# Preparing the shared weights of an expert layer in eight pieces beside sixteen batches, and loading the first token columns quarter by quarter

## The chip, the cores and the metric

The kernel runs on one core of one Trainium2 chip. A core has five engines with their own instruction streams: PE (TensorE) multiplies matrices, DVE (VectorE) and ACT (ScalarE) work elementwise, POOL (GpSimd) is a slower general engine that here also issues indirect DMAs, and SP (SyncE) issues plain DMAs. They wait for each other through semaphores. The metric is the device time of one execution, in microseconds (us).

## The reference, cut to what matters

```
H = x @ W.T + (x @ A[idx].T) @ Bm[idx].T * s[idx]    # 16 batches of 256 tokens, 512 wide: "conditioning"
scores = softmax(H @ gate_w.T)                       # 64 experts, top 6, weights normalised
buf[e, pos] = H[token]                               # at most CAP tokens for each expert
y = sum over the token's experts of w * (silu(buf @ w_gate) * (buf @ w_up)) @ w_down
out = x + y + (silu(H @ sh_gate.T) * (H @ sh_up.T)) @ sh_down.T      # shared expert, 704 wide
```

All is float32. The kernel gets that precision from two parts of each operand: `hi`, the number rounded to TensorE's fast 32-bit format (a copy into an fp32r tile), and `lo = x - hi`. `split_mm` (L104 to 109) makes three multiplications of each product: hi*hi, hi*lo, lo*hi.

## The kernel before, in words

The program has three stages, one behind the other.

1. **Batches** (`over_batches`, L242). Each engine runs `slot(b)` for b = 0 to 15; 1 to 12 are a loop over pairs, 13 to 15 are written out (`left` says how many batches are still to come). In a slot PE multiplies the batch by W (24 multiplications, for each half i of the tokens all four k quarters of the 512 inputs) and by the adapters (6), transposes H (8), places the tokens of batch b-1 (`place`, L736), starts the adapters of batch b+1 (12), and multiplies by the gate (16). ACT copies H and its transpose out of PSUM, splits x of b+2, and takes the exponentials. DVE does the routing: `place(b-1)` (first instruction L544), `publish(b-1)`, `adapters(b+1)`, `route(b)` (L562 to L588, in it the split of x of b+2, L509). It is a chain of some 25 small dependent instructions; its last one (L588) makes `m_ready`, for which PE's `place` (L738) waits in the next slot. PE's `place` in turn releases DVE's L544.
2. **Groups** (`over_groups`): 8 groups of 512 tokens go through the shared expert. H comes back transposed from DRAM into `ht_raw`, and is split into `hth` (ACT, `columns_hi`) and `htl` (DVE, `columns_lo`, L595). These three tiles are the tiles of the conditioning weights, `wt_raw`, `wth`, `wtl`, under new names, so nothing can be written there until PE is through with W.
3. **Experts**: gather, two multiplications, scatter with addition, for some 220 tiles of tokens.

The shared expert's weights lie in `wh` and `wl` (hi and lo, 4352 columns each). Before, POOL prepares them at its start: seven pieces (four of 1408 columns, three of 1024), each loaded by POOL's own queue into one of two halves of `sh_raw` and then copied (L377) and subtracted (L379) on POOL. Only then does POOL begin the scatters of the routing table (`scatter`, L396: 12 indirect DMAs for each batch). PE waits for all pieces (L848) ahead of the groups.

Order is that of the code on each engine; there is no scheduler. In slot 15 ACT splits the first columns (L474) behind its copies of H, and DVE (L595) behind `place(14)` and `publish(14)` and ahead of `route(15)`.

Of the kernel before, what the change touches and what calls it, by code (L numbers as in the profile page):

```python
# [4 lines left out]
P = 128  # L5
TOK, D = 4096, 512
# [15 lines left out]
LD = WROW // NLD  # L22
GU0, DN0 = 0, KD * 2 * F
# [14 lines left out]
def moe_kernel(nc, xT, xn, WT, AT, BT, scal, idx, gwT, cst, pad, shg, shd, wE, out):  # L38
# [12 lines left out]
    with top:  # L51
# [60 lines left out]
        with ExitStack() as ctx:  # L112
# [4 lines left out]
            sh_raw = w_raw[:, 0:4 * FS].rearrange("p (a n) -> p a n", a=2)  # L117
# [105 lines left out]
            sh_hi, sh_lo, picked = sem("sh_hi"), sem("sh_lo"), sem("picked")  # L223
            htr_loaded, hth_ready, htl_ready = sem("htr_loaded"), sem("hth_ready"), sem("htl_ready")
            sgu_done, ssilu_done, sm_ready, smh_ready, sml_ready = (sem("sgu_done"), sem("ssilu_done"), sem("sm_ready"),
                                                                    sem("smh_ready"), sem("sml_ready"))
            up_moved = sem("up_moved")
# [6 lines left out]
            shared_pieces = []  # L234
            for k in range(KD):
                shared_pieces.append((shgh[:, k, :], shgl[:, k, :], sh_raw[:, k % 2, :], shg[:, k * 2 * FS:(k + 1) * 2 * FS]))
            for n, (f, m) in enumerate(((0, 2), (2, 2), (4, 2))):
                shared_pieces.append((shdh[:, f:f + m, :].rearrange("p f d -> p (f d)"),
                                      shdl[:, f:f + m, :].rearrange("p f d -> p (f d)"),
                                      sh_raw[:, n % 2, 0:m * D], shd[:, f:f + m, :].rearrange("p f d -> p (f d)")))  # L240
# [22 lines left out]
            with nc.Block() as block:  # L263
                @block.sync
                def _(sp):
# [52 lines left out]
                    def group(n, first, last):  # L318
                        for i in range(4):
# [8 lines left out]
                            if i == 0 and not last:  # L328

                                sp.wait_ge(htl_ready, n + 1)  # L330
                                sp.dma_start(ht_raw[:], HT_d[n + 1]).then_inc(htr_loaded, 16)
# [30 lines left out]
                def _(pool):  # L362
                    def load_shared(n):
                        _, _, dst, src = shared_pieces[n]
                        pool.dma_start(dst, src).then_inc(shared_loaded, 16)


                    pool.wait_ge(cst_ready, 1)
                    load_shared(0)
                    for n, (hi, lo, piece, _) in enumerate(shared_pieces):  # L370

                        pool.wait_ge(shared_loaded, 16 * (n + 1))
                        if n + 1 < len(shared_pieces):
                            if n >= 1:
                                pool.wait_ge(sh_lo, n)
                            load_shared(n + 1)
# [40 lines left out]
                def _(act):  # L417
# [27 lines left out]
                    def slot(b, par, first, left):  # L445
                        for i in range(2):
# [10 lines left out]
                        if left == 0:  # L457

                            columns_hi(0, True)
# [722 lines left out]
```

## Time and profile before

| | us |
|---|---|
| median of 3 runs | 2170.68 (2169.0 to 2171.16) |
| the profiled execution | 2167.37 |
| its span | 2165.3 |

| engine | busy us | share of the span |
|---|---|---|
| PE | 2102.9 | 97% |
| DVE | 1189.2 | 55% |
| ACT | 811.6 | 37% |
| POOL | 925.4 | 43% |

The batches end and the groups begin at about 223 us of the span, and the experts begin at about 619 us. The shares are means over stages that have different limits: DVE is busy for 55% of the whole span but for 110.43 of 131.03 us in the steady part of the batches. What moves only the first stage has to be read there.

### The profile page before, as it was taken

Reading aid. Unit: us, or ns where it says so; the run is one execution under the profiler, and the core shown is the slowest. Engines: PE = TensorE matmul, PEld = TensorE weight load, DVE = VectorE, ACT = ScalarE, POOL = GpSimd, SP = SyncE. Lnnn points to the kernel's source line nnn. Section 1 sums busy time; section 2 is a strip of 40 time slices with the busy share of each in tenths; the row PEclk is TensorE's granted clock in tenths of the full one; section 3 lists DMA queues with packets and bytes.
Section 4 is the critical chain, followed back from the end, with each engine's and each line's share of the span. In section 5 each row is a group of like instructions: output and inputs, shape, how many; then the busy total and the mean of one; then the engine's idle time right before and its main releaser. Section 6 shows DMA issues by size and latency. Waiting matters only on the chain.

```text
span 2165.3 us, 49628 instructions
## 1 busy us (share of the span) xinstructions
PE 2102.9 (97%) x11667; PEld 1863.3 (86%) x11668; DVE 1189.2 (55%) x2327; ACT 811.6 (37%) x1701; POOL 925.4 (43%) x1152
## 2 busy tenths in 40 slices
PE   7899999999979999999999999999999999999996
PEld 6788777777769999999999999899999999999996
DVE  6888532222245555555655555555555656555653
ACT  3343211111124344444444434444444444444442
POOL 5777771000023444444444444444444444444444
PEclk8999999999989999999999999999999999999998
DMA  6343222111256677767777766777667767777764
GB/s 222 118 143 120 88 70 87 58 58 58 90 146 155 158 176 175 168 160 188 172 171 178 172 149 160 167 173 190 162 166 184 179 168 182 170 172 176 180 141 73
DMA packets 122966, 320.52 MB, mean 148 GB/s; under 512 B 20545, under 2 KB 29505, under 8 KB 121730
## 3 DMA queue, kind: packets, MB, share of 16 engines
q0 software_dynamic: 57696, 122.92, 30.1%
q1 hardware_dynamic: 65250, 197.35, 28.7%
q8 instruction: 11, 0.18, 0.0%
q14 instruction: 9, 0.07, 0.0%
HBM read 234.54 MB, written 86.18 MB: 148 GB/s over the span
## 4 chain that ended last, share of the span: by engine, by line
PE 66%; DMA 4%; issue 1%; POOLq 0%; POOL 0%; DVE 0%; ACT 0%; DVEq 0%
PE o_ps L107 7%; PE o_ps L109 7%; PE o_ps L108 7%; PE g_ps L107 7%; PE g_ps L109 6%; PE u_ps L109 6%; PE u_ps L108 6%; PE g_ps L108 6%; PE u_ps L107 6%; PE xt_ps L1074 5%; PE ht_ps L1101 3%; DMA xg<-H_rows,idxc 3%; DMA out_dram<-eo,idxd 1%; POOLq L870 0%; POOL out_dram L941 0%
## 5 line engine op out<-in xcount | busy, mean ns | idle before, releaser
L941 POOL DMA_INDIRECT out_dram<-eo,idxd x224 | 361.2, 1613 | 281.8 <-DVE eo L1030 186.1
L914 POOL DMA_INDIRECT xg<-H_rows,idxc x224 | 227.8, 1017 | 510.2 <-PE xt_ps L1074 259.0
L1030 DVE TENSOR_SCALAR eo<-o_ps,wT 128x512 f32 (+1 forms) x223 | 167.4, 751 | 395.6 <-DMA out_dram<-eo,idxd 200.4
L1036 DVE TENSOR_TENSOR wl<-w_raw,wh x512 | 343.9, 714 | 6.8 <-ACT wh L988 6.3
L107 PE MATMUL g_ps<-wh,xgh 128*128 128x352 f32 x892 | 307.3, 344 | 2.5 <-DVE xgl L1016 1.8
L988 ACT CAST wh<-w_raw x512 | 302.8, 645 | 9.4 <-DMA w_raw<-wE_dram 7.4
L107 PE MATMUL o_ps<-wh,hh 128*128 128x512 f32 (+1 forms) x669 | 285.5, 427 | 11.2 <-DVE hl L1049 11.2
L109 PE MATMUL g_ps<-wh,xgl 128*128 128x352 f32 x892 | 288.8, 324 | 0.0
L109 PE MATMUL u_ps<-wh,xgl 128*128 128x352 f32 x892 | 288.6, 324 | 0.0
L108 PE MATMUL u_ps<-wl,xgh 128*128 128x352 f32 x892 | 288.6, 323 | 0.0
L108 PE MATMUL g_ps<-wl,xgh 128*128 128x352 f32 x892 | 288.5, 323 | 0.0
L107 PE MATMUL u_ps<-wh,xgh 128*128 128x352 f32 x892 | 287.7, 322 | 0.0
L992 ACT ACTIVATE gs<-g_ps 128x352 f32<-128x352 f32 x223 | 103.4, 464 | 438.6 <-PE u_ps L109 438.6
L109 PE MATMUL o_ps<-wh,hl 128*128 128x512 f32 (+1 forms) x669 | 264.9, 396 | 0.0
L108 PE MATMUL o_ps<-wl,hh 128*128 128x512 f32 (+1 forms) x669 | 264.5, 395 | 0.0
L1041 DVE TENSOR_TENSOR hm<-gs,u_ps 128x352 f32<-128x352 f32 x223 | 116.0, 520 | 237.4 <-ACT gs L992 236.7
L997 ACT CAST hh<-ht_ps 128x256 fp32r<-128x256 f32 x223 | 83.0, 372 | 422.4 <-PE ht_ps L1101 422.4
L396 POOL DMA_INDIRECT slot_token<-pair_now,scI_now x192 | 204.7, 1066 | 67.9 <-issue 54.9
L107 PEld LDWEIGHTS g_ps<-wh,xgh 128*128 128x128 f32 x892 | 168.2, 189 | 7.8 <-issue 6.5
L108 PEld LDWEIGHTS g_ps<-wl,xgh 128*128 128x128 f32 x892 | 168.9, 189 | 0.0
L109 PEld LDWEIGHTS g_ps<-wh,xgl 128*128 128x128 f32 x892 | 168.4, 189 | 0.0
L107 PEld LDWEIGHTS u_ps<-wh,xgh 128*128 128x128 f32 x892 | 168.2, 189 | 0.0
(209 smaller groups left out, 3734.2 us busy)
## 6 DMA issues: line engine op xcount, KB each, us to landing
w_raw<-wE_dram SPq DMA_DIRECT2D x256, 544.0 KB
xraw<-xT_dram SPq DMA_DIRECT2D x16, 512.0 KB
H_rows<-H_s SPq DMA_DIRECT2D x16, 512.0 KB
H_cols<-HT_s SPq DMA_DIRECT2D x16, 512.0 KB, 4.0
wt_raw<-H_cols SPq DMA_DIRECT2D x8, 1024.0 KB
xraw<-xn_dram SPq DMA_DIRECT2D x32, 256.0 KB, 2.7
out_dram<-xraw SPq DMA_DIRECT2D x32, 256.0 KB, 2.0
out_dram<-eo,idxd POOLq DMA_INDIRECT x226, 4.9
```

Of the source, the lines that this page charges most:

```text
L107: nc.tensor.matmul(out_, lh, rh, start=first, stop=False)
L108: nc.tensor.matmul(out_, lh, rl, start=False, stop=False)
L109: return nc.tensor.matmul(out_, ll, rh, start=False, stop=last)
L396: pool.indirect_dma_start(out=slot_d, out_offset=bass.IndirectOffsetOnAxis(ap=scI_now[par][:, n:n + 1], axis=0), in_=pair_now[par][:, i, k ...
L914: pool.indirect_dma_start(out=xg[:], out_offset=None, in_=H_d, in_offset=bass.IndirectOffsetOnAxis(ap=idxc[par][:], axis=0)).then_inc(xg_l ...
L941: pool.indirect_dma_start(out=out, out_offset=bass.IndirectOffsetOnAxis(ap=idxd[par][:], axis=0), in_=eo[:, par * D:(par + 1) * D], in_off ...
L988: act.copy(wh16[:, q % (2 * NCH), :], raw16[:, q % (2 * NCH), :]).then_inc(wh_ready, 1)
L992: act.activation(gs[:], g_ps[:, 0:F], ACT.Silu).then_inc(silu_done, 1)
L1030: dve.tensor_scalar(eo[:, bass.ds((g & 1) * D, D)], o_ps[:], wT[:, bass.ds(col, 1)], None, ALU.mult).then_inc(eo_ready, 1)
L1036: dve.tensor_tensor(wl16[:, q % (2 * NCH), :], raw16[:, q % (2 * NCH), :], wh16[:, q % (2 * NCH), :], ALU.subtract).then_inc(wl_ready, 1)
L1041: dve.tensor_tensor(hm[:], gs[:], u_ps[:, 0:F], ALU.mult).then_inc(hm_ready, 1)
L1074: last = nc.tensor.transpose(xt_ps[:, k * P:(k + 1) * P], xg[:, k * P:(k + 1) * P], ident[:])
```

## The change

- **Shared weights.** POOL no longer prepares them. They lie in DRAM as one array `shw` of eight pieces of 1088 columns. SP loads piece i between the two stores and loads of a pair of batches, once DVE is through with the piece before (`sh_lo`); there is one buffer. ACT copies hi of piece i at the end of slot 2i+1 and DVE subtracts lo at the end of its slot 2i+1; the eighth piece stands behind slot 14, and its load behind SP's loop. POOL begins with the scatters.
- **Slot 15.** PE multiplies by W k by k, both halves for a k, and raises `wt_free` after each k. ACT copies the quarters of `hth` at the start of slot 15, each when its `wt_free` is there, and DVE subtracts the quarters of `htl` ahead of `place(14)`. The counts of `hth_ready` and `htl_ready` start from 4 in place of 1.

```diff
@@ over_batches
-            def over_batches(eng, slot):
+            def over_batches(eng, slot, piece=lambda n: None):
                 slot(0, 0, True, 2)
                 with eng.Fori(0, BATCH // 2 - 2) as i:
                     slot(2 * i + 1, 1, False, 2)
+                    piece(i)
                     slot(2 * i + 2, 0, False, 2)
                 slot(BATCH - 3, 1, False, 2)
+                piece(BATCH // 2 - 2)
                 slot(BATCH - 2, 0, False, 1)
+                piece(BATCH // 2 - 1)
                 slot(BATCH - 1, 1, False, 0)
@@ sync
-                    with sp.Fori(0, BATCH // 2 - 1) as i:
+                    def load_shared(n, first=False):
+                        if not first:
+                            sp.wait_ge(sh_lo, n)
+                        sp.dma_start(sh_raw, shw[n]).then_inc(shared_loaded, 16)
+                    def pair_of_batches(i, first=False):
                         load(2 * i + 2, 0)
                         store(2 * i, 0, i)
+                        load_shared(i, first)
                         load(2 * i + 3, 1)
                         store(2 * i + 1, 1, i)
+                    pair_of_batches(0, True)
+                    with sp.Fori(1, BATCH // 2 - 1) as i:
+                        pair_of_batches(i)
+                    load_shared(NSH - 1)
...
@@ gpsimd
-                    pool.wait_ge(cst_ready, 1)
-                    load_shared(0)
-                    for n, (hi, lo, piece, _) in enumerate(shared_pieces):
...
-                        pool.tensor_copy(hi, piece).then_inc(sh_hi, 1)
-                        pool.wait_ge(sh_hi, n + 1)
-                        pool.tensor_tensor(lo, piece, hi, ALU.subtract).then_inc(sh_lo, 1)
@@ scalar
                     def slot(b, par, first, left):
+                        if left == 0:
+                            act.wait_ge(htr_loaded, 16)
+                            for k in range(KD):
+                                act.wait_ge(wt_free, k + 1)
+                                act.copy(hth[:, k, :], ht_raw[:, k, :]).then_inc(hth_ready, 1)
...
-                        if left == 0:
-                            columns_hi(0, True)
...
+                    def shared_hi(n):
+                        act.wait_ge(shared_loaded, (n + 1) * 16)
+                        act.copy(shh[:, n, :], sh_raw).then_inc(sh_hi, 1)
@@ vector
+                        if left == 0:
+                            for k in range(KD):
+                                dve.wait_ge(hth_ready, k + 1)
+                                dve.tensor_tensor(htl[:, k, :], ht_raw[:, k, :], hth[:, k, :], ALU.subtract).then_inc(htl_ready, 1)
                         if not first:
                             place(b - 1, 1 - par, base)
                             publish(b - 1, 1 - par, base)
-                        if left == 0:
-                            columns_lo(0)
-                        else:
+                        if left != 0:
                             adapters(b + 1)
                         route(b, par, base, left)
...
+                    def shared_lo(n):
+                        dve.wait_ge(sh_hi, n + 1)
+                        dve.tensor_tensor(shl[:, n, :], sh_raw, shh[:, n, :], ALU.subtract).then_inc(sh_lo, 1)
@@ tensor, slot
+                        for i, k in [(i, k) for k in range(KD) for i in range(2)] if left == 0 else \
+                                [(i, k) for i in range(2) for k in range(KD)]:
...
+                            if left == 0 and i == 1:
+                                done.then_inc(wt_free, 1)
```

On DVE, at the end of `slot(2i+1)` and the start of `slot(2i+2)` in the loop, stands before:

```order
L76 REGISTER_ALU
L587 TENSOR_TENSOR acc<-acc,M 128x64
L76 REGISTER_ALU
L588 TENSOR_TENSOR acc<-acc,M 128x64
L544 TENSOR_TENSOR w_raw<-hot,pos_ps 128x768
L76 ISA
```

and now (line numbers are those of the changed file; L586 was L588, L542 was L544):

```order
L78 REGISTER_ALU
L586 TENSOR_TENSOR acc<-acc,M 128x64
L611 REGISTER_ALU
L612 ISA
L612 TENSOR_TENSOR wl<-w_raw,wh 128x1088
L542 TENSOR_TENSOR w_raw<-hot,pos_ps 128x768
L78 ISA
```

The subtraction of 1088 columns, L612, has come in between the last instruction of the routing and the first one of `place`.

On DVE from the last instruction of `route(14)` on, before:

```order
L588 TENSOR_TENSOR acc<-acc,M 128x64
L544 TENSOR_TENSOR w_raw<-hot,pos_ps 128x768
L545 TENSOR_REDUCE pos<-w_raw 128x12
L546 SCALAR_TENSOR_TENSOR dst<-pos,base 128x12
L547 TENSOR_SCALAR over<-pos 128x12
L548 TENSOR_TENSOR sc<-over,dst 128x12
L552 TENSOR_SCALAR tokf<-tokf 128x2
L554 COPY pair<-tokf 128x12
L555 COPY pair<-w 128x12
L556 CAST scI<-sc 128x12
L595 TENSOR_TENSOR wtl<-wt_raw,wth 128x2048
L562 TENSOR_REDUCE nm<-lg_ps 128x2
```

and now (L601 is the quarters of `htl`; L554 was L556):

```order
L612 TENSOR_TENSOR wl<-w_raw,wh 128x1088
L601 TENSOR_TENSOR wtl<-wt_raw,wth 128x512 x4
L542 TENSOR_TENSOR w_raw<-hot,pos_ps 128x768
L543 TENSOR_REDUCE pos<-w_raw 128x12
L544 SCALAR_TENSOR_TENSOR dst<-pos,base 128x12
L545 TENSOR_SCALAR over<-pos 128x12
L546 TENSOR_TENSOR sc<-over,dst 128x12
L550 TENSOR_SCALAR tokf<-tokf 128x2
L552 COPY pair<-tokf 128x12
L553 COPY pair<-w 128x12
L554 CAST scI<-sc 128x12
L560 TENSOR_REDUCE nm<-lg_ps 128x2
```

The eighth piece and four subtractions of 512 columns stand ahead of `place`, and the one of 2048 columns behind `publish` is gone.

On SP behind the loop over pairs, before (the H_rows and H_cols rows are the stores of batches 14 and 15, wt_raw is the load of the first columns):

```order
L294 COMPARE_AND_BRANCH
L301 DMA wt_raw<-H_cols 128x2048
L284 DMA H_rows<-H_s 128x2x512
L286 DMA H_cols<-HT_s 512x1x256
L284 DMA H_rows<-H_s 128x2x512
L286 DMA H_cols<-HT_s 512x1x256
```

and now:

```order
L307 COMPARE_AND_BRANCH
L297 DMA w_raw<-shw_dram 128x1088
L312 DMA wt_raw<-H_cols 128x2048
L283 DMA H_rows<-H_s 128x2x512
L285 DMA H_cols<-HT_s 512x1x256
L283 DMA H_rows<-H_s 128x2x512
L285 DMA H_cols<-HT_s 512x1x256
```

The load of the eighth piece, which waits for DVE's seventh subtraction, stands ahead of the load of the first columns and of both stores.

## Rows read from the trace of the kernel before

**Rows 1.** Timeline of PE, batches 14, 15, first group (start, length, idle before).
```profile
205.03 0.20 PE L739 MATMUL pos_ps<-M,tri 128*128 128x64 bf16 x1 [0.34 <-DVE acc L588]
...
216.76 0.19 PE L739 MATMUL pos_ps<-M,tri 128*128 128x64 bf16 x1
...
216.90 2.00 PE L783 MATMUL lg_ps<-gw,HT_s 128*128 128x64 f32 x16
222.78 0.76 PE L107 MATMUL H_ps<-wth,wh 128*128 128x512 f32 x1 [3.88 <-DVE wtl L595]
223.34 0.63 PE L108 MATMUL H_ps<-wtl,wh 128*128 128x512 f32 x1
223.77 0.63 PE L109 MATMUL H_ps<-wth,wl 128*128 128x512 f32 x1
...
228.64 0.39 PE L109 MATMUL HT_ps<-wth,wl 128*128 128x512 f32 x1
228.87 0.40 PE L107 MATMUL HT_ps<-wth,wh 128*128 128x512 f32 x1
```

**Rows 2.** Timeline of PE, batches 1 to 3.
```profile
30.61 1.25 PE L773 MATMUL HT_ps<-ident,H_s 128*128 128x128 f32 x8
38.86 0.23 PE L739 MATMUL pos_ps<-M,tri 128*128 128x64 bf16 x1 [7.00 <-DVE acc L588]
...
53.41 1.27 PE L773 MATMUL HT_ps<-ident,H_s 128*128 128x128 f32 x8
60.26 0.23 PE L739 MATMUL pos_ps<-M,tri 128*128 128x64 bf16 x1 [5.57 <-DVE acc L588]
...
73.91 0.19 PE L739 MATMUL pos_ps<-M,tri 128*128 128x64 bf16 x1
```

**Rows 3.** Batches 4 to 13 (start:end, length, PE, PEld, DVE, ACT, POOL, granted clock).
```profile
74.00:205.03 131.03, 130.01 (x771) 107.61 (x769) 110.43 (x330) 53.94 (x123) 98.76 (x107) 1.00 0.43 137
```

**Rows 4.** Timeline of DVE, batches 1 to 5.
```profile
39.30 0.95 DVE L544 TENSOR_TENSOR w_raw<-hot,pos_ps 128x768 f32<-128x768 f32 x1 [0.49 <-PE pos_ps L740]
...
41.27 3.03 DVE L546 SCALAR_TENSOR_TENSOR dst<-pos,base 128x12 f32<-128x12 f32 x1
...
74.22 0.96 DVE L544 TENSOR_TENSOR w_raw<-hot,pos_ps 128x768 f32<-128x768 f32 x1 [1.05 <-PE pos_ps L740]
...
99.96 0.17 DVE L546 SCALAR_TENSOR_TENSOR dst<-pos,base 128x12 f32<-128x12 f32 x1
```

**Rows 5.** Timeline of DVE, batches 14 and 15.
```profile
205.36 0.95 DVE L544 TENSOR_TENSOR w_raw<-hot,pos_ps 128x768 f32<-128x768 f32 x1 [0.38 <-PE pos_ps L740]
...
216.04 0.19 DVE L588 TENSOR_TENSOR acc<-acc,M 128x64 bf16<-128x64 bf16 x1
...
220.34 2.29 DVE L595 TENSOR_TENSOR wtl<-wt_raw,wth 128x2048 fp32r<-128x2048 f32 x1
...
229.62 0.19 DVE L588 TENSOR_TENSOR acc<-acc,M 128x64 bf16<-128x64 bf16 x1
```

**Rows 6.** DVE by line, 74 to 205 us (count, busy, mean, idle before).
```profile
L509 DVE TENSOR_TENSOR sml<-xraw,smh 128x1024 fp32r<-128x1024 f32 x11 | 13.3, 1213 | 0.0
L544 DVE TENSOR_TENSOR w_raw<-hot,pos_ps 128x768 f32<-128x768 f32 x11 | 10.5, 954 | 5.1 <-PE pos_ps L740 5.1
```

**Rows 7.** Timeline of POOL, the same stretch.
```profile
41.10 3.18 POOL L379 TENSOR_TENSOR wl<-w_raw,wh 128x1408 fp32r<-128x1408 f32 x1
...
57.24 0.22 POOL L389 COPY scI_now<-scI 128x12 int32<-128x12 int32 x1
```

**Rows 8.** Timeline of ACT at the start, weight quarters.
```profile
8.27 2.18 ACT L425 CAST wth<-wt_raw 128x512 fp32r<-128x512 f32 x4 [1.72 <-DMA wt_raw<-WT_dram]
```

**Rows 9.** Page of the profile, POOL's scatters (busy, mean ns, idle before).
```profile
L396 POOL DMA_INDIRECT slot_token<-pair_now,scI_now x192 | 204.7, 1066 | 67.9 <-issue 54.9
```

**Rows 10.** DMA issues (engine, count, KB, us to landing).
```profile
wt_raw<-WT_dram SPq DMA_DIRECT2D x1, 1024.0 KB, 6.5
```

**Rows 11.** Timeline of DVE at the start, the four weight quarters.
```profile
8.92 2.50 DVE L514 TENSOR_TENSOR wtl<-wt_raw,wth 128x512 fp32r<-128x512 f32 x4 [1.11 <-ACT wth L425]
```

More of the change, by code:

```diff
@@ L22 @@
 LD = WROW // NLD
+NSH = 8
+SHP = 2 * WROW // NSH
 GU0, DN0 = 0, KD * 2 * F
@@ L35, with moe_kernel @@
 NF = 2
-def moe_kernel(nc, xT, xn, WT, AT, BT, scal, idx, gwT, cst, pad, shg, shd, wE, out):
+def moe_kernel(nc, xT, xn, WT, AT, BT, scal, idx, gwT, cst, pad, shw, wE, out):
     f32, f32r, bf16, i32, u32 = (mybir.dt.float32, mybir.dt.float32r, mybir.dt.bfloat16,
@@ L223, in moe_kernel @@
             sh_hi, sh_lo, picked = sem("sh_hi"), sem("sh_lo"), sem("picked")
+            shh, shl = (t[:].rearrange("p (n c) -> p n c", c=SHP) for t in (wh, wl))
             htr_loaded, hth_ready, htl_ready = sem("htr_loaded"), sem("hth_ready"), sem("htl_ready")
@@ L226, in moe_kernel @@
                                                                     sem("smh_ready"), sem("sml_ready"))
-            up_moved = sem("up_moved")
+            up_moved, wt_free = sem("up_moved"), sem("wt_free")
             so_done, y_done, x_res = sem("so_done"), sem("y_done"), sem("x_res")
             HALF = FSC[5][1]
[L234 to L240, printed above, removed]
-            def over_batches(eng, slot):
+            def over_batches(eng, slot, piece=lambda n: None):
                 slot(0, 0, True, 2)
@@ L468, in slot, with columns_hi @@
                                            accum_out=S[:, i:i + 1]).then_inc(exp_done, 1)
-                    def columns_hi(n, first):
+                    def columns_hi(n):
                         act.wait_ge(htr_loaded, 16 * (n + 1))
-                        if not first:
-                            act.wait_ge(sgu_done, 6 * n)
+                        act.wait_ge(sgu_done, 6 * n)
                         act.copy(hth[:], ht_raw[:]).then_inc(hth_ready, 1)
@@ L493, in group @@
                         else:
-                            columns_hi(n + 1, False)
-                    over_batches(act, slot)
+                            columns_hi(n + 1)
+                    def shared_hi(n):
+                        act.wait_ge(shared_loaded, (n + 1) * 16)
+                        act.copy(shh[:, n, :], sh_raw).then_inc(sh_hi, 1)
+                    over_batches(act, slot, shared_hi)
                     act.wait_ge(h_stored, 16 * BATCH)
@@ L754, in slot @@
                     def slot(b, par, first, left):
-                        for i in range(2):
-                            for k in range(KD):
-                                if first and i == 0:
-                                    pe.wait_ge(w_lo, k + 2)
-                                split_mm(H_ps[i][:], xh[par][:, k, i * P:(i + 1) * P], xl[par][:, k, i * P:(i + 1) * P],
-                                         wth[:, k, :], wtl[:, k, :], k == 0, False)
+                        for i, k in [(i, k) for k in range(KD) for i in range(2)] if left == 0 else \
+                                [(i, k) for i in range(2) for k in range(KD)]:
+                            if first and i == 0:
+                                pe.wait_ge(w_lo, k + 2)
+                            done = split_mm(H_ps[i][:], xh[par][:, k, i * P:(i + 1) * P], xl[par][:, k, i * P:(i + 1) * P],
+                                            wth[:, k, :], wtl[:, k, :], k == 0, False)
+                            if left == 0 and i == 1:
+                                done.then_inc(wt_free, 1)
                         if first:
@@ L846, in _ @@
                     over_batches(pe, slot)
[L848 removed]
+                    pe.wait_ge(sh_lo, NSH)
                     over_groups(pe, group)
```

26 lines of the change are left out of this document (9 added, 17 removed).

## The prediction

> **What bounds the kernel now.** I read the busy shares, the waits of PE, the timelines of PE, DVE and POOL in the first stage, and last the hand-over from batches to groups. PE is busy for 97% of the span, so a gain must be a wait of PE's that goes, or a stretch at its low clock. In the groups PE has no waits and its work is the same afterwards, so I follow everything to one moment: the first multiplication of the first group, at 222.78 us [rows 1]. What it gains the end gains.
>
> Ahead of it PE stands still in two places. In batches 1 and 2 it waits for `m_ready` ahead of `place`, 7.00 and 5.57 us, and then runs slowly for a while [rows 2]. At the hand-over it waits 3.88 us for the low part of the first columns, and then starts 0.43 us apart in place of 0.23 [rows 1]: two widths of 512 at the two levels of its clock, 1.2 and 2.4 GHz.
>
> Between them, from 74 to 205 us, PE is busy for 130.01 of 131.03 us at a granted clock of 1.00 and DVE for 110.43 [rows 3]. DVE's 84% looks like room, but there is hardly any: the rest is mostly the hand-on from one small dependent instruction to the next. From one L544 to the next eleven batches take (205.36 - 74.22)/11 = 11.92 us [rows 4, 5]. DVE's only idle time worth naming in them is ahead of L544, 5.1 us over 11, which is 0.46 each [rows 6]; so its chain runs 11.46. PE needs 216.76 - 205.03 = 11.73 us from `place` to `place` when it does not wait [rows 1]. The two are within some per cent of each other, and what is put on DVE in this stage is nearly all paid.
>
> **The early stretch.** PE is ready for `place(0)` when its transposes end, at 30.61 + 1.25 = 31.86 [rows 2]. Why is DVE late? At 41.27 its L546, on 12 columns, takes 3.03 us; the same instruction at 99.96 takes 0.17 [rows 4]. POOL's subtraction of a shared piece runs from 41.10 to 44.28 [rows 7], and DVE's instruction ends with it. The Trainium skill, page "SBUF — State Buffer", section "Who interferes with whom", says that a DVE instruction with two SBUF inputs and a GpSimd instruction that reads SBUF exclude each other for the whole instruction. By that rule, the trace agrees (3.03 against 3.18 us).
>
> The seven pieces go, and with them this. L544 of batch 1 then comes some 0.4 us after PE is ready, at 32.25 in place of 39.30: 7.05 us. The two batches from there to 74.22 take 34.92 us and should take 2 * 11.92 = 23.84: 11.08 us. Together 18.1 us. POOL's scatters begin earlier than 57.24 [rows 7]; they run beside the steady batches already, so their price is in the 11.92.
>
> **What the pieces cost.** Eight copies on ACT: ACT is busy for 53.94 of 131.03 us [rows 3] and has the exponentials behind it and nothing due before H of the next batch is done; one copy of 1088 columns, at the rate of the quarters (2.18/4 for 512) [rows 8] some 1.2 us, is hidden there; behind it stand the copies of H, for which ACT waits on PE. So nothing; if the cover failed, 1.2 us a pair.
>
> Eight subtractions on DVE. 1024 columns take 1.213 us [rows 6]; 1088 take 1.29, and as the next instruction is issued a little before the end, I count 1.25. The subtraction follows `m_ready`, so PE's `place` and the way back run behind it and the 0.46 us of idle time are used up: 0.79 net. PE takes part of it as a wait of about 1 us ahead of `place` in each second batch. Seven pieces lie between batch 1's L544 and batch 14's: 5.5 us. Bounds for one: nothing, if it all fits in waits, and 1.5, if it uses no idle time and is held up by POOL's small copies (0.22) [rows 7]. I take 0.79, since rows 6 give both terms. Early stretch less pieces: 12.6 us, and L544 of batch 14 at 192.8.
>
> The plain reading of the same section would have these subtractions shut out by POOL's DMA work as well, since it says that GpSimd's port pair is also DVE's second one; a scatter's instruction takes 1.07 us [rows 9], so seven would cost up to 7.5 us more. Rows 6 speak against it: eleven subtractions with two SBUF inputs ran among the scatters at a mean of 1213 ns.
>
> Eight loads on SP's queue: each waits for DVE's subtraction of the piece before, and behind it stand the load of an x that is split only in the next batch, and the next batch's store, so that a wait of a microsecond or two has most of a batch (11.9 us) in hand. Nothing. The eighth is different: the load of the first columns and the stores of batch 14 stand behind it, and can go out only at 193, when the loop's last subtraction is done. A load of 1024 KB landed after 6.5 us with others around it [rows 10], so the columns are there at about 200. ACT's quarters (2.18 us) [rows 8] are done at 202 to 203. DVE comes to them only at 204.9 (below): some 2 us of cover.
>
> **The hand-over.** Before, from L544 of batch 14 to the first group it takes 222.78 - 205.36 = 17.42 us: the chain of batch 14 to 216.23 (10.87), then `place`, `publish`, and L595 from 220.34 to 222.63, and 0.15 to PE [rows 5, 1]. After: 10.87, the eighth piece 1.25, four subtractions of 512 columns 2.50 [rows 11], and 0.15, which is 14.77: 2.65 us less. PE's gate multiplications end 2.14 us after `place(14)` [rows 1], that is 13.0 after L544, so 1.75 us of waiting are left of 3.88. What is late next is DVE's program order, not W: `wt_free` comes at PE's pace, four quarters of about 1.4 us from the start of slot 15, long before DVE is there.
>
> Does the clock hold over 1.75 us? It fell after 7.00, 5.57 and 3.88 us and held after 0.34 [rows 2, 1]. No row lies between. 1.75 is a little nearer to 0.34, so I take that it holds: twelve multiplications at 0.23 in place of 0.43 us are 2.4 us. Bounds: 0 and 2.4. In the first group DVE is through with `route(15)` some 4 us later against the group's start than before (`place`, `publish` and the routing, 229.81 - 216.23 - 2.29 = 11.3 us, now begin when the group does, and end 10.5 to 11.3 us into it; before 7.0). PE needs the first `sm_ready` after two blocks of 24 multiplications, 11.1 us, so I allow 0.3 us of wait there, inside the rounding.
>
> **The sum.** 18.1 - 5.5 + 2.65 + 2.4 = 17.6 us, from 2167.37 of the profiled execution to 2149.8. The median of the runs is 3.3 above the profiled one, so 2153.1. Its own range is 2149 to 2158: the clock at the hand-over (-2.4) and pieces at 1.1 in place of 0.79 (-2.2).
>
> **Rivals.**
> 1. *The quarters bring nothing.* If the load of the first columns lands late, ACT's quarters and copies of H slide, and PE stands at the hand-over for 3.9 us as before, with the low clock: only 12.6 us are left, 2158.1. For it: the load now waits for DVE, and stands behind 1088 columns and ahead of two stores in one queue. Against: the 2 us of cover. 0.15.
> 2. *The early stretch is only half POOL's doing.* Batches 1 to 3 then save 9 in place of 18.1: 2162.2. For it: scatters now run in these batches too. Against: the 3.03 that ends with POOL's instruction, and batches among scatters at 11.92. 0.07.
> 3. *Pieces cost nothing*, since PE and not DVE sets the pace: 5.5 us more, 2147.6. Against: PE's need is 11.73 where 11.92 are taken. 0.08.
> 4. *Slower: PE's clock falls behind each piece.* PE now waits about 1 us ahead of `place` seven times. If each wait drops the clock as the 5.57 did, a batch from `place` to `place` takes 73.91 - 60.26 = 13.65, and as after 7.00, 53.41 + 1.27 - 38.86 = 15.8 [rows 2], in place of DVE's 11.84. That is 1.8 to 4.0 for each piece, 13 to 28 us; with the clock low at the hand-over too, 2155.5 + 20 = 2175.5 in the middle. It decides from 2.8 us a piece on. For it: no row shows a wait of 1 us. Against: PE is otherwise busy without a gap. 0.05.
>
> **Chances.** The forecast 0.65, the rivals 0.15, 0.07, 0.08 and 0.05. Less than 0.2% (4.3 us) is about what a measurement of this kernel can't tell from none. Faster 0.92, the same 0.03 (rivals 2 and 4 at their mild ends), slower 0.05. Range 2147.5 to 2161: it reaches to rival 3 and past rival 1.
>
> **What would show it.** POOL's first scatter before 40 us. The `place` waits of 7.00 and 5.57 gone, L546 at 0.17 everywhere, and in their place seven waits of PE of 0.8 to 1.2 us, every second batch, with a clock of 1.00. L544 of batch 14 at about 193, pairs of batches of 24.6 us against 23.8. DVE's four quarters back to back, right behind the eighth piece, and not waiting for ACT; PE's wait ahead of the first group at 1.5 to 2.0 us with starts 0.23 apart. The groups and experts as long as before. I would be wrong if a piece costs over 1.5 us, if new waits appear for x or H's stores behind SP's load, or if the first group gains a wait for `sm_ready` of more than a microsecond.

## The result and the profile after

The changed kernel takes 2154.15 us (median of 5 runs, 2151.62 to 2160.53), the one before 2169.0 us on the same chip (5 runs, 2164.23 to 2171.16): a ratio of 0.9941, with a 95% interval of 0.993 to 0.9953. That is faster by 0.6%, and inside the predicted range. The profiled execution of the changed kernel took 2153.87 us, span 2152.1; the one before 2167.37, span 2165.3. So 13.5 us went in the profiled pair, where the working had 17.6. The median was forecast at 2153.1 with an offset of 3.3 us between median and profiled run, and that offset was not there this time (0.3). That the median came out within 1.1 us of the forecast is largely luck: this error cancelled most of the other, and it is the other that has to be explained.

The early stretch first. The timelines of PE and of DVE, batches 1 to 3, answer to [rows 2, 4] (start, length, idle before and what ended it):
```profile
30.87 0.19 PE L743 MATMUL pos_ps<-M,tri 128*128 128x64 bf16 x1
...
43.12 0.20 PE L743 MATMUL pos_ps<-M,tri 128*128 128x64 bf16 x1 [0.37 <-DVE acc L586]
...
55.81 0.20 PE L743 MATMUL pos_ps<-M,tri 128*128 128x64 bf16 x1 [0.70 <-DVE acc L586]
```
```profile
31.19 0.96 DVE L542 TENSOR_TENSOR w_raw<-hot,pos_ps 128x768 f32<-128x768 f32 x1 [1.03 <-PE pos_ps L744]
...
33.16 0.17 DVE L544 SCALAR_TENSOR_TENSOR dst<-pos,base 128x12 f32<-128x12 f32 x1
...
43.10 1.29 DVE L612 TENSOR_TENSOR wl<-w_raw,wh 128x1088 f32 x1
44.31 0.95 DVE L542 TENSOR_TENSOR w_raw<-hot,pos_ps 128x768 f32<-128x768 f32 x1
...
56.14 0.95 DVE L542 TENSOR_TENSOR w_raw<-hot,pos_ps 128x768 f32<-128x768 f32 x1 [0.39 <-PE pos_ps L744]
```
The waits of 7.00 and 5.57 us are gone, the small instruction (L546 before, L544 now) takes 0.17 in place of 3.03 us, and batch 3 is placed at 56.14 in place of 74.22. A batch without a piece takes 56.14 - 44.31 = 11.83 us, one with a piece 44.31 - 31.19 = 13.12. POOL, whose first entry in [rows 7] was a subtraction, starts with the scatters:
```profile
36.70 1.30 POOL L389 DMA_INDIRECT slot_token<-pair_now,scI_now  x1 [0.98 <-POOL pair_now L383]
```
The steady stretch, 74 to 191 us, as in [rows 3] (start:end, length, PE, PEld, DVE, ACT, POOL, granted clock, DMA share, GB/s):
```profile
74.00:191.00 117.00, 113.24 (x666) 92.83 (x665) 100.73 (x294) 51.16 (x108) 89.26 (x93) 1.00 0.43 139
```
DVE has gone from 84% to 86% of the stretch and PE from 99% to 97%: the pace is now DVE's. PE's waits from 20 to 209 us (us in total, times, longest):
```profile
PE pos_ps L743 <- DVE acc L586: 4.2, 7, 0.7
PE HT_ps L780 <- ACT H_s L448: 4.0, 1, 4.0
```
The first row holds six of the seven expected waits, 0.50 to 0.70 us each, and one of 0.37 (at 43.12) that comes before any piece; the seventh fell into the wait of the second row. They are shorter than forecast. The second row was not forecast: PE stands for 4.0 us in the middle of batch 15, ahead of its transposes. The timelines there answer to [rows 5, 1], in the order SP's queue, ACT, DVE, PE:
```profile
191.44 0.34 SPq L297 DMA_DIRECT2D w_raw<-shw_dram  x1
191.84 1.73 SPq L312 DMA_DIRECT2D wt_raw<-H_cols  x1
193.61 0.43 SPq L283 DMA_DIRECT2D H_rows<-H_s  x1
```
```profile
201.43 2.18 ACT L443 CAST wth<-wt_raw 128x512 fp32r<-128x512 f32 x4 [4.07 <-DMA wt_raw<-H_cols]
204.17 1.07 ACT L448 COPY H_s<-H_ps 128x512 f32<-128x512 f32 x2 [0.56 <-DMA H_rows<-H_s]
```
```profile
203.60 2.49 DVE L601 TENSOR_TENSOR wtl<-wt_raw,wth 128x512 fp32r<-128x512 f32 x4
```
```profile
200.44 0.39 PE L111 MATMUL H_ps<-bth,xal 128*128 128x512 f32 x1
204.80 1.97 PE L780 MATMUL HT_ps<-ident,H_s 128*128 128x128 f32 x8 [3.98 <-ACT H_s L448]
...
206.80 3.66 PE L790 MATMUL lg_ps<-gw,HT_s 128*128 128x64 f32 x16
210.21 0.77 PE L109 MATMUL H_ps<-wth,wh 128*128 128x512 f32 x1
```
Reading upwards: PE waits for ACT's copy of H of batch 15; ACT does its four quarters first, and they wait for the first columns; these were issued at 191.84 and landed 9.6 us later. Even after the quarters, ACT's H copy waits 0.56 us for the store of batch 14 out of the same buffer, which stood behind that load in SP's queue. PE then takes its transposes and the gate at the low clock (3.66 us for sixteen that take 2.00 at full clock [rows 1]). DVE's quarters, as forecast, wait for nobody; the wait is only no longer ahead of the first group, it is ahead of the transposes.

Where the 13.5 us come from. Executions differ by up to 3.3 us in when the first batch gets going (SP's first store of H stands at 18.18 to 21.45 in the traces here; their first loads land at different times, and before the change POOL's first copy comes only at 21.38), so I count from that store. Its row before and after:
```profile
19.80 0.43 SPq L284 DMA_DIRECT2D H_rows<-H_s  x1
```
```profile
18.83 0.41 SPq L283 DMA_DIRECT2D H_rows<-H_s  x1
```
Three marks, counted from it: DVE's first instruction of `place` in slot 14 ("batch 14 placed" below, after the slot; the tokens it places are those of batch 13), the first multiplication of the first group, and the thirteenth, which takes the low clock's cost in.

| from the first store, us | batch 14 placed | group, first | group, thirteenth |
|---|---|---|---|
| before | 185.56 | 202.98 | 208.24 |
| changed | 172.50 | 191.38 | 195.67 |
| saved | 13.06 | 11.60 | 12.57 |

With the first store 0.97 us earlier that is 13.5 us, and the first expert's multiplication is 13.3 us earlier (605.94 for 619.23). From there to the end both take 1546 us. The forecast for the three marks was 12.6, then 15.25, then 17.6.

### The profile page after: what moved, and what is told of

It is laid out like the page before. It is cut to its first block, busy times and chain, and to the rows that moved or that the text cites. A ratio compares the mean times of both kernels' runs of the same rounds, so it can differ in the third digit from the quotient of the medians.

```text
span 2152.1 us, 49650 instructions
## 1 busy us (share of the span) xinstructions
PE 2100.2 (98%) x11667; PEld 1858.5 (86%) x11668; DVE 1181.2 (55%) x2338; ACT 819.7 (38%) x1712; POOL 894.6 (42%) x1131
## 4 chain that ended last, share of the span: by engine, by line
PE 66%; DMA 4%; issue 1%; POOLq 0%; POOL 0%; DVE 0%; DVEq 0%; ACT 0%
PE o_ps L109 7%; PE o_ps L111 7%; PE o_ps L110 7%; PE g_ps L109 7%; PE u_ps L111 6%; PE g_ps L111 6%; PE g_ps L110 6%; PE u_ps L110 6%; PE u_ps L109 6%; PE xt_ps L1081 4%; PE ht_ps L1108 3%; DMA out_dram<-eo,idxd 2%; DMA xg<-H_rows,idxc 2%; POOLq L877 0%; DVE xgl L1023 0%
```

## Experiments

All were run beside the kernel before on the same chip. Each is the changed kernel with one edit, unless it says otherwise.

**SP's queue.** The load of the eighth piece goes behind the load of the first columns and the stores of batch 14, which don't need it.
```
                     sp.wait_ge(ht_stored, 16 * (BATCH - 2))
-                    load_shared(NSH - 1)
                     sp.dma_start(ht_raw[:], HT_d[0]).then_inc(htr_loaded, 16)
                     store(BATCH - 2, 0, NG - 1)
+                    load_shared(NSH - 1)
                     store(BATCH - 1, 1, NG - 1)
```


> The changed kernel, with SP's load of the eighth piece behind the load of the first columns and the stores of batch 14. Theory (the queue order delays the hand-over): in the changed kernel ACT's copy of H in batch 15 starts at 204.17 us, released by the store of batch 14, and PE stands 3.98 us ahead of its transposes. With the order turned, that wait goes, DVE's four quarters (203.60 to 206.09) are last, the first group starts at about 206.2 in place of 210.21, with starts 0.23 us apart: 4 to 5 us less than the changed kernel, 2149. Rival (the DMA engines are simply full at that time): the wait stays within a microsecond of 3.98 and the time within 1 us of the changed kernel's.

Measured: 2154.7 us (2153.5 to 2156.47, 4 runs), ratio 0.9937 [0.992, 0.9954], where 2149 was expected. Timeline of ACT, then PE:
```profile
197.88 2.19 ACT L443 CAST wth<-wt_raw 128x512 fp32r<-128x512 f32 x4
200.15 1.29 ACT L448 COPY H_s<-H_ps 128x512 f32<-128x512 f32 x2
```
```profile
200.79 1.36 PE L780 MATMUL HT_ps<-ident,H_s 128*128 128x128 f32 x8
202.56 0.20 PE L743 MATMUL pos_ps<-M,tri 128*128 128x64 bf16 x1 [0.41 <-DVE acc L586]
...
206.26 0.48 PE L109 MATMUL H_ps<-wth,wh 128*128 128x512 f32 x1 [1.59 <-DVE wtl L601]
206.57 0.40 PE L110 MATMUL H_ps<-wtl,wh 128*128 128x512 f32 x1
206.81 0.58 PE L111 MATMUL H_ps<-wth,wl 128*128 128x512 f32 x1
207.18 0.63 PE L109 MATMUL H_ps<-wth,wh 128*128 128x512 f32 x1
```
ACT's quarters wait for nothing, PE's wait ahead of the transposes is gone, and what stands is the forecast's own hand-over: batch 14 placed to first group 206.26 - 191.30 = 14.96 us (forecast 14.77, with the queue as it was 18.88), and a wait of 1.59 us ahead of the group (forecast 1.75). So the late load was the cause of the 4 us at the hand-over. The load of the first columns went out at 181.7 and landed after 6.3 us, not 9.6. The last rows also refute a step of the forecast, and what this run itself was expected to show (starts 0.23 apart): the clock did not hold over 1.59 us. The first two multiplications take 0.48 and 0.40 us, the fourth 0.63, and from 207.18 to 210.17 they start 0.43 apart.

The total did not show the 4 us: it is 0.6 us above the changed kernel's 2154.15, and the runs of either scatter by more than that. So both were run again, this one twice, as the same programs.

> The changed kernel itself, to be compared with the two others of this call. Theory: first group at 210.2 within 1 us, PE's wait for H's copy in batch 15 at 3 to 5 us in this profile too, experts' stage (first gate multiplication to the end) within 1545 to 1553 us. Rival (the late store of batch 14 was an accident of one profile): that wait under 1 us and the first group at 206 to 207.

> The kernel with only SP's order turned, again, beside the changed kernel on the same chip. Theory: its first group starts 4 us earlier (206.26 against 210.21), and the 6.5 us that it lost in the experts' stage in its one profile are scatter between runs, so that over five rounds its median is 3 to 4 us below the changed kernel's. Rival (an earlier start costs something in the experts' stage, so that the time is given back): medians within 1.5 us, and again 4 us or more longer in the experts' stage.

Measured: changed 2155.85 us (2154.54 to 2160.3, 5 runs), ratio 0.9955 [0.994, 0.9969]; SP's order 2153.89 (2150.74 to 2156.82, 5 runs), 0.9938 [0.9923, 0.9954], and the third time (with its expectation below) 2153.19. The intervals overlap; by totals alone this is not settled. Up to the marks it is: the thirteenth multiplication, counted from the first store, stood at 195.67 and 193.96 in the changed kernel, and at 191.91, 191.90 and 191.94 with SP's order. That is 2.1 to 3.8 us, and the spread of the changed kernel is that of the load's landing (ACT waited 4.07 us for it in one trace, 3.10 in the other, and PE then 3.98 and 2.67 us ahead of its transposes, where 3 to 5 had been expected again). The first group of the changed kernel stood at 210.21 and 208.33, with SP's order at 206.26, 205.79 and 206.17.

Whether the end gains these 2 to 4 us is open. From the first expert's multiplication to the end the changed kernel took 1546.2 and 1549.6 us, SP's order 1552.6, 1550.5 and 1549.3. That is the rival named before the second run (the earlier start is given back later, by 4 us or more): against the first trace of the changed kernel it holds (3.1 to 6.4 us), but the pair run side by side differs by 0.8 us only. The medians of that pair differ by 2.0 us in favour of SP's order, between the 1.5 of the rival and the 3 to 4 of the theory. No run separates the two.

**The hand-over alone:** the kernel before, with the last batch k by k and the quarters, and POOL's pieces as they were.

> The kernel before, with only the second part of the change (k by k in batch 15, quarters on ACT and DVE, quarters ahead of place). POOL still prepares the pieces. Theory: the load of the first columns goes out early as before, DVE's chain of batch 14 ends at 216.2, four quarters end at 218.7, the first group starts at 218.9 in place of 222.78 and at the full clock: 3.9 + 2.4 = 6.3 us less than before, 2161 profiled. Rival (the quarters bring nothing by themselves, since DVE's place and routing only move behind the group and PE waits for sm_ready there): within 1 us of before.

Measured: 2161.95 us (2159.02 to 2163.46, 7 runs), 0.997 [0.9959, 0.9982]. Timeline of ACT, then PE:
```profile
209.66 0.62 ACT L450 CAST wth<-wt_raw 128x512 fp32r<-128x512 f32 x1
210.99 0.62 ACT L450 CAST wth<-wt_raw 128x512 fp32r<-128x512 f32 x1 [0.71 <-PE H_ps L109]
```
```profile
216.45 2.00 PE L788 MATMUL lg_ps<-gw,HT_s 128*128 128x64 f32 x16
218.34 0.47 PE L107 MATMUL H_ps<-wth,wh 128*128 128x512 f32 x1
```
With nothing of pieces in the queue, the columns are there long before and each quarter follows PE (1.3 to 1.4 us apart, as the prediction had it for `wt_free`). PE has no wait at the hand-over and keeps its clock (the early waits are there as before): the thirteenth multiplication at 201.79 from the first store, 6.45 us better than before. That is the 3.88 us of waiting and the low clock's 2.4 together (6.3 was expected), and it agrees with the total (0.3%, 6.5 us).

**The pieces alone:** the changed kernel with the hand-over as it was.

> The changed kernel with the hand-over of before: the pieces on ACT and DVE, the columns split whole behind H's copies on ACT and behind publish on DVE. Theory: the early stretch gives 18.1 us, seven pieces take back 5 (0.7 each as measured), and the late load and stores cost at the hand-over: first group at about 212, with a low clock, 10 to 11 us less than before. Rival (most of the gain is the hand-over): under 6 us less than before.

Measured: 2161.19 us (2153.66 to 2164.81, 10 runs), 0.9965 [0.9951, 0.9979]. Batch 14 is placed at 172.58 from the first store, as in the changed kernel, and the thirteenth multiplication stands at 196.76. ACT's H copy waits here too:
```profile
205.55 1.07 ACT L443 COPY H_s<-H_ps 128x512 f32<-128x512 f32 x2 [5.49 <-DMA H_rows<-H_s]
```
It waits for batch 14's store directly, without the quarters ahead of it; the load of the first columns took 8.8 us to land. So the fault of the queue belongs to the pieces and was there with the old hand-over. The two parts' totals add up roughly, 0.3 and 0.35% to 0.6%. The marks say it finer: 6.45 and 11.48 would be 17.9 us, and the change has 12.57, so of the hand-over's 6.45 only 1.1 are left beside the pieces (2.8 by the second trace of the changed kernel). Of the 5.4 that are missing in the first trace SP's order gave back 3.8, and 1.6 is the clock, which falls again with it (4.43 us from the first to the thirteenth multiplication, 2.87 with the hand-over alone).

**What the pieces cost DVE.** ACT makes a second copy of each piece, and DVE's subtractions are left out, so the low parts are not the real ones.
```
 in shared_hi, ScalarE:
+                        act.copy(shl[:, n, :], sh_raw).then_inc(sh_lo, 1)
 in shared_lo, VectorE:
-                        dve.wait_ge(sh_hi, n + 1)
-                        dve.tensor_tensor(shl[:, n, :], sh_raw, shh[:, n, :], ALU.subtract).then_inc(sh_lo, 1)
-                    over_batches(dve, slot, shared_lo)
+                    over_batches(dve, slot)
```
(SP's queue as in the changed kernel; its wait for `sh_lo` is met by ACT, one slot earlier.)

> The changed kernel, in which DVE does not subtract the low parts of the shared weights; ACT writes a second copy of the piece in their place, so the low parts are not those of the reference. Theory (DVE's chain sets the pace and a piece costs it 0.7 to 0.8): pairs of batches take 23.8 in place of 24.5 us, L542 of batch 14 comes 5 us earlier, and PE's waits ahead of place are 0.3 or less. Rival (PE sets the pace, the subtractions fall into its waits): pairs stay at 24.5 and the gain is under 1.5 us.

Measured: 2144.63 us (2141.68 to 2149.97, 4 runs), 0.9893 [0.987, 0.9916]. PE's waits from 20 to 209 us:
```profile
PE pos_ps L741 <- DVE acc L587: 0.4, 1, 0.4
PE H_ps L109 <- DVE wtl L602: 0.3, 1, 0.3
```
Batch 14 is placed at 167.18 from the first store, 5.32 us before the 172.50 with the pieces: 0.76 for each of seven, forecast 0.79. Against before it is 185.56 - 167.18 = 18.4 us for the early stretch, forecast 18.1. The thirteenth multiplication stands at 183.90, 8.0 us before that of SP's order: seven pieces 5.3, the eighth 1.1, and 1.6 for the clock, which stays up after a wait of 0.30. It also shows that the pieces' copies on ACT cost nothing, even twice over: eleven batches take (185.36 - 54.72)/11 = 11.88 us each, and 11.92 before, with no copies.

**POOL's lock.** The forecast rested on one row of 3.03 us. In the changed kernel POOL was given its own work again, on columns nobody uses: in the first of two experiments ten additions that read and write SBUF, in the second 29 fillings that only write it. (Ahead of each loop shown stands one filling more, which is counted in the 29.)
```
+                    own = w_raw[:, SHP:SHP + 1408]
+                    for n in range(10):
+                        pool.wait_ge(busywork, n + 1)
+                        pool.tensor_tensor(own, own, own, ALU.add).then_inc(busywork, 1)
```
```
+                    for n in range(28):
+                        pool.wait_ge(busywork, n + 1)
+                        pool.memset(own, 0.0).then_inc(busywork, 1)
```


> The changed kernel; ahead of its scatters POOL adds 1408 columns of SBUF to themselves ten times, some 34 us from 13 us on, a stand-in for the seven pieces' work whose result nobody uses. Theory (DVE's instructions with two SBUF inputs are shut out while a POOL instruction reads SBUF): DVE's routing of batches 0 to 2 is stretched as in the kernel before, single small instructions take up to 3 us, PE waits 5 to 7 us ahead of place twice, and L542 of batch 3 comes 15 to 18 us later than in the changed kernel (56.14). Rival (the early loss came from the shared weights' loads or from the clock): L542 of batch 3 within 2 us of the changed kernel's.

> As the kernel with POOL's ten additions, but with 29 fills of the same 1408 columns, which read nothing. Theory by the trace's reading (only reads of SBUF by POOL shut out DVE's two-input instructions): DVE's instructions keep their lengths (L544 at 0.17, the split of x at 1.21 to 1.23) and L542 of batch 3 is within 1 us of the changed kernel's 56.14. Rival (any POOL instruction of this length shuts DVE out): the same stretch as with the additions, 10 us or more.

Measured, one run each beside one of before (2169.53 us): with reads 2165.08, with writes 2163.63. Timeline of DVE with reads:
```profile
33.94 0.82 DVE L579 CAST ixf<-ix 128x12 f32<-128x12 uint32 x1
...
34.99 2.37 DVE L581 TENSOR_SCALAR ssum<-ssum 128x2 f32<-128x2 f32 x1
...
37.60 2.38 DVE L583 TENSOR_TENSOR w<-top,rsum 128x12 f32<-128x12 f32 x1
```
and with writes only:
```profile
27.48 1.18 DVE L579 CAST ixf<-ix 128x12 f32<-128x12 uint32 x1
...
28.89 1.09 DVE L581 TENSOR_SCALAR ssum<-ssum 128x2 f32<-128x2 f32 x1
...
30.22 0.17 DVE L583 TENSOR_TENSOR w<-top,rsum 128x12 f32<-128x12 f32 x1
```
Look at the third row of each: the instruction with two SBUF inputs is shut out by POOL's reads (2.38 us) and not by its writes (0.17). That is the rule on which the forecast stood. But the first two, a cast and a scalar operation with one SBUF input, are shut out by both (either takes 0.17 once the fillings are over), for at most about one POOL instruction, 2.86 us long with reads and 1.33 with writes. I had expected the writes to cost nothing, batch 3 placed within a microsecond of 56.14; it was placed at 65.50, with reads at 71.86 (expected 15 to 18 us late, it was 15.7; PE's loss was one wait of 10.77 us, not two of 5 to 7). The Trainium skill, page "SBUF — State Buffer", section "Who interferes with whom", says in its next bullets that copies, casts and scalar operations can enter modes that use both port pairs, and that such an instruction and one of GpSimd's then block each other whole. The trace agrees (1.09 us for 0.17 beside fillings that read nothing), and I had left that out. The sum of the early stretch was right because it was read from whole batches, not from the one instruction. Batch 14 is placed 14.9 us later with reads and 8.2 later with writes, counted from the first store: 28.6 us of POOL's reads give back most of what the end of POOL's pieces had gained (18.4 us, above; they took POOL 29.7). Part of the other 3.5 us is hidden by the mark, since the additions begin at 14.69, ahead of the first store: DVE's first small subtraction then (L538) takes 2.30 us for 0.43. How much of it stays open.

**Halves, one buffer.** A try at a better version: a whole piece adds 0.76 to a pair of batches in which the other batch's idle time stays unused. Two halves of 544 columns, one behind each batch, should use both; SP's order as above.
```
+                            sp.wait_ge(sh_lo, 2 * n)
...
+                        dve.tensor_tensor(shl[:, n, 0:CH], sh_raw[:, 0:CH], shh[:, n, 0:CH], ALU.subtract).then_inc(sh_lo, 1)
...
+                        dve.tensor_tensor(shl[:, n, CH:SHP], sh_raw[:, CH:SHP], shh[:, n, CH:SHP], ALU.subtract).then_inc(sh_lo, 1)
```


> The kernel with SP's order turned, in which DVE subtracts a piece in two halves of 544 columns, one behind each batch of a pair. Theory (only the part of a subtraction that is longer than the 0.38 us from m_ready to the next place is paid): a half takes some 0.6 us start to start, so every batch is 11.46 + 0.6 = 12.1 us, a pair 24.15 in place of 24.52, and the first group starts 2.3 us earlier than with whole pieces, at 204.0; the median is 2 to 3 us lower than that kernel's, as far as the experts' stage lets it show. Rival (what is paid is the columns, however they are cut, and a second instruction adds its own start): pairs stay at 24.5 or grow, first group at 206.3 or later.

Measured: 2174.41 us (2170.34 to 2178.04, 10 runs), 1.003 [1.0019, 1.0041]: slower than before all changes. Timelines of SP and ACT:
```profile
58.56 0.36 SPq L300 DMA_DIRECT2D w_raw<-shw_dram  x1
59.19 0.34 SPq L294 DMA_DIRECT2D xraw<-xT_dram  x1
59.79 0.41 SPq L286 DMA_DIRECT2D H_rows<-H_s  x1
```
```profile
64.93 1.05 ACT L429 CAST smh<-xraw 128x1024 fp32r<-128x1024 f32 x1 [4.24 <-DMA xraw<-xT_dram]
```
SP's load of the next piece waits for the second half, done at 58.4. Behind it in the queue stand the load of an x, which goes out at 59.19 (at 45.07 in the next experiment), and a store of H, at 59.79 (there 54.44). ACT waits for the x (20.6 us over 6 batches), DVE for ACT (15.5 us), PE for DVE (16.6 us). A wait put into a queue costs what stands behind it: here batch 14 is placed 22.4 us later than with whole pieces.

**Halves, two buffers.** The same, but pieces alternate between two buffers, and SP waits for the piece two back; and SP's order again beside it.
```
+            def sh_raw(n, a=0, b=SHP):
+                base = (n % 2) * SHP
...
-                            sp.wait_ge(sh_lo, 2 * n)
+                            sp.wait_ge(sh_lo, 2 * n - 1)
```
(`sh_lo` starts at one here.)

> The subtraction of a piece in two halves of 544 columns, one behind each batch, as in the experiment with halves, but with two buffers for the raw pieces: SyncE's load of a piece waits for the halves of the piece two before, not one before. If that experiment was slow only because SyncE stood at its wait for the second half with x loads and H stores behind it, this wait is now met when SyncE comes to it: SyncE's load of the second piece is issued before 49 us (58.56 there), TensorE's waits for x (ScalarE's copies of xraw behind the DMA, 20.6 us over 6 there) go under 4 us, batches 1 to 14 take VectorE 12.1 to 12.3 us each, batch 14's first small instruction stands at 190 to 191.5 us, the first shared group at 203 to 205 us, no second half of the last piece being 1.3 us behind the route (205.79 and 206.26 with the order of SyncE's queue alone), and the median is 2151 to 2154 us. If the halves themselves cost (their fixed part, more waits, the batches' cover), the first group is at 208 us or later and the median 2157 us or more.

> The changed kernel with SyncE's load of the eighth piece behind the loads and stores of the last two batches, for comparison on the same chip: the first shared group at 205.8 to 206.3 us, the median 2154 us, within 1.5 us. If the halves with two buffers are worth their 1.9 us (half a piece's 1.25 us and its placing), this one is 1 to 3 us slower than they are; if not, the two are within 1 us.

Measured: two buffers 2152.57 us (2148.43 to 2156.15, 6 runs), 0.993 [0.9912, 0.9947]; SP's order 2153.19 (2151.26 to 2155.29, 6 runs), 0.9936 [0.992, 0.9952]. Timelines of SP and DVE:
```profile
44.40 0.37 SPq L302 DMA_DIRECT2D w_raw<-shw_dram  x1
45.07 0.56 SPq L296 DMA_DIRECT2D xraw<-xT_dram  x1
```
```profile
43.79 0.95 DVE L547 TENSOR_TENSOR w_raw<-hot,pos_ps 128x768 f32<-128x768 f32 x1
...
55.95 0.95 DVE L547 TENSOR_TENSOR w_raw<-hot,pos_ps 128x768 f32<-128x768 f32 x1
...
68.30 0.95 DVE L547 TENSOR_TENSOR w_raw<-hot,pos_ps 128x768 f32<-128x768 f32 x1
```
The load of the second piece is out at 44.40 and no wait for x is left, and batch 14 is placed 22.8 us earlier than with one buffer: the single buffer was the cause of the loss. But the gain that the halves were tried for is hardly there. Two batches take 68.30 - 43.79 = 24.51 us; with the whole piece 68.86 - 44.31 = 24.55. Batch 14 is placed at 172.08 for 172.5, and the thirteenth multiplication stands at 191.29 for 191.9: 0.6 us, where I had expected 1 to 3. Over twelve batches, in which either kernel subtracts six pieces, both take 147.0 us, and DVE's rows say where the gain went: the 2.3 us of idle time that whole pieces leave ahead of L542 (0.38 in each of six batches) are used up, but twelve halves are busy for 8.8 us where six pieces are for 7.8, and 1.5 us of idle time stands ahead of them where 0.2 does ahead of the pieces. No total tells the two apart. Of the versions that leave nothing out it has the lowest median, by 0.6 us and inside the scatter.

| from the first store, us | batch 14 placed | group, first | group, thirteenth |
|---|---|---|---|
| changed, again | 172.51 | 189.49 | 193.96 |
| SP's order (first, second, third) | 172.52, 172.53, 172.59 | 187.48, 187.48, 187.53 | 191.91, 191.90, 191.94 |
| hand-over alone | 185.49 | 198.92 | 201.79 |
| pieces alone | 172.58 | 191.75 | 196.76 |
| no subtraction on DVE | 167.18 | 181.02 | 183.90 |
| halves, one buffer | 194.91 | 209.64 | 212.51 |
| halves, two buffers | 172.08 | 186.87 | 191.29 |

## Why the prediction was right, and where it was not

1. *The early stretch, 18.1 us:* right. 18.4, from the experiment without DVE's subtractions. The mechanism, POOL shutting out DVE, is shown by giving POOL work again, which costs 14.9; I had too small a set of DVE's instructions in it. Rival 2 (half of it) falls.
2. *Seven pieces at 0.79 us:* right, 0.76. Rival 3 (free) falls: taking them away gave 5.3 us at batch 14. What the prediction called the plain reading, that scatters would shut the subtractions out, falls too: L612 took 1.28 to 1.29 us among them. It was not a fair reading. The same section of the Trainium skill (page "SBUF — State Buffer", "Who interferes with whom") goes on to infer that a subtraction of two SBUF inputs takes only the read side of the shared pair and descriptor generation needs the write side, so that they do not meet; the trace agrees.
3. *Seven short waits of PE, clock held:* six were there, 0.63 us on the mean in place of 0.8 to 1.2, and the clock stayed at 1.00. Rival 4 falls. It would have fallen at its own wait of 1 us too: the clock held over 1.07 us (POOL's writes) and 1.10 (one buffer).
4. *"ACT's quarters (2.18 us) [rows 8] are done at 202 to 203. DVE comes to them only at 204.9 (below): some 2 us of cover."* This step failed. It priced the load at 6.5 us, where it took 9.6, and it asked only whether DVE's quarters would wait. They didn't. But ACT's copy of H stands behind ACT's quarters, and PE's transposes wait for that copy. The prediction had named these copies in rival 1 and not followed them in the sum. The cost is 18.88 - 14.77 = 4.1 us (2.2 in the second trace of the changed kernel), and SP's order gives it back (14.96). So rival 1 came true in its mechanism and its condition ("the load now waits for DVE, and stands behind 1088 columns and ahead of two stores"), and in its sum: 12.6 us left, and 12.57 by the thirteenth multiplication. What it had wrong is that the quarters bring nothing: the change saves 1.1 us more than the pieces alone do (195.67 for 196.76; 2.8 in the second trace). The median fell nearer to the forecast's 2153.1 than to this rival's 2158.1 mostly because of the offset.
5. *The clock holds at the hand-over, 2.4 us:* wrong. In the changed kernel PE had stood 3.98 us and ran slowly from 204.80 to 213; of the 2.4 us the group kept 0.97. Even with about the forecast's own wait (1.59 to 1.67 us, four traces) the clock fell, after the group had begun, and cost 1.6 us. The prediction had chosen "holds" because 1.75 lies nearer to 0.34 than to 3.88, with no row between. The 1.75 itself rests on a slip: it puts the end of the gate 13.0 us after L544, but by [rows 1, 5] `place(14)` stands 216.76 - 205.36 = 11.40 after it and the gate's end 13.54, which leaves 1.2. With SP's order the gate ended at 13.4 and the wait was 1.59.
6. *The groups and experts as before:* right in the pair, 1546 us from the first expert's multiplication to the end in both, and no wait for `sm_ready`. Over the other traces that stretch scatters from 1545 to 1553 us.

By terms: +0.5 in the early stretch, -4.1 at the hand-over, -1.4 by the clock, and +0.97 by the earlier start of that execution: -4.1 us, from the forecast 17.6 to 13.5.

## What to carry to other kernels

When a transfer is made to wait, look at what stands behind it in the queue of the engine that issues it, and follow each of these to the engine that needs it next, past the engine that the change is about. Where a load's slack is a microsecond or two, move loads that nothing waits for behind those that something does; here that took 2 to 4 us off the hand-over and added no wait ahead of it. And where totals scatter by 4 us, count from a common early mark to a mark just behind the place in question: here three traces of one program agreed within 0.04 us. But look how far two traces of the other program lie apart (1.7 us here), and remember that a mark says nothing of what comes behind it.

## What the runs showed of the hardware

- TensorE's granted clock fell after much shorter waits than 3.88 us: after 1.59, 1.60, 1.60 and 1.67 us (three traces of SP's order and one of two buffers), within the first four multiplications of the group, and it was back some eight multiplications later. It stayed up after waits of 0.25 to 0.76 us, and after 0.92 (POOL's reads), 1.07 (POOL's writes) and 1.10 us (one buffer). It fell after 1.42 us (one buffer). The rows of PE around the last two, where twelve multiplications of 256 columns start 0.12 us apart at the high level and 0.21 at the low one:
```profile
101.18 0.20 PE L749 MATMUL pos_ps<-M,tri 128*128 128x64 bf16 x1 [1.10 <-DVE acc L589]
...
101.96 0.28 PE L110 MATMUL xa_ps<-sml,ath 128*128 128x256 f32 x1
```
```profile
186.67 0.20 PE L749 MATMUL pos_ps<-M,tri 128*128 128x64 bf16 x1 [1.42 <-DVE acc L589]
...
187.57 0.41 PE L110 MATMUL xa_ps<-sml,ath 128*128 128x256 f32 x1
```
- POOL instructions that only write SBUF hold up DVE's casts, copies and scalar operations on 2 or 12 columns (0.17 us becomes 0.5 to 1.24), and leave those with two SBUF inputs (L583, 0.17) and reductions (L580, 0.17) alone. POOL's reads hold up those with two SBUF inputs as well (2.38); a reduction took 0.17 beside them too.
- A load of 1024 KB that was issued right behind one of 544 KB and ahead of two stores of 512 KB landed after 9.6, 8.9 and 8.8 us (changed kernel twice, pieces alone), and its issue alone held SP for 1.73, 1.19 and 1.23 us. Issued by itself it landed after 5.4 to 6.3 (four traces), and its issue took 0.35.
